# Aggregating layers 1 and 2 of a gated graph network from two float32r parts instead of one float32 matrix

## The chip, the cores and the metric

The kernel runs on one NeuronCore of a Trainium2 chip. The metric is the device time of one execution in microseconds (us). It was timed three times before the change: 287.55, 287.69 and 288.91 us, median 287.69 us. A fourth execution was taken with the hardware profiler, and every row below is from that one.

## The reference

Sixty-four graphs of 128 nodes with 128 features each. The state starts as the rectified layer norm of x, and three layers of aggregation and a GRU cell follow:

```
A = (adj != 0)                      # [64, 128, 128], about one entry in 16 is 1
h = max(layernorm(x), 0)
for i in range(3):
    m    = h @ weight[i]
    aggr = einsum('bst,bsd->btd', A, m)
    gi, gh = aggr @ w_ih.T + b_ih, h @ w_hh.T + b_hh
    r = sigmoid(gi_r + gh_r);  z = sigmoid(gi_z + gh_z)
    n = tanh(gi_n + r * gh_n)
    h = (1 - z) * n + z * h
out = x + h
```

## The kernel before, in words

**Tiling.** The graphs are worked in 16 groups of four (`PER`), each group a tile of 128 partitions by 512 columns (`COLS`). A step is one layer of one group; there are 48 steps, and `order` lists them as pairs (layer, group). Most of the list is the pattern (0, i), (1, i-1), (2, i-2); the first nine steps and the last nine are in another order. The state `h` is held turned (features on partitions), so that the gates are products with stationary weights and 512 moving columns.

**The arithmetic of a step.** The kernel aggregates the state first and multiplies by weight and w_ih in one product (`v_hi`, `v_lo`) afterwards. For the aggregation (`aggregate`, L889) the state has to stand with nodes on partitions. So TensorE transposes it (`transpose_state`, L858, four 128x128 blocks into the PSUM bank `ps_t`), ScalarE copies it to SBUF (`take_transposed`, L495, tile `nat`, L505), and TensorE multiplies each of the four blocks (stationary) with the 0/1 mask of its graph (128 moving columns) into `ps_g`, in float32 (L903). For layer 0 the source is `relu_nat`, and no transpose is in the way. ScalarE and VectorE then take `ps_g` apart into `g_hi` (L523) and `g_lo` (L697), both float32r, whose sum carries the float32 value. Every gate is three float32r products of 512 columns for each of its operands (L910 to L912: high by high, high by low, low by high), into `ps_hn`, `ps_r`, `ps_in` and `ps_z`. VectorE then does `rh` (`reset_product`, L706), `candidate_input` (L712), `difference` (L719) and `new_state` (L725); ScalarE does the sigmoids and the tanh; GpSimd multiplies by z (L393) and makes the low part of the next state (L399).

**The order of the work.** Each engine runs through slots s = 0 to 49, one step's gates a slot, in an order that is written out by hand in its function `slot`; slots 11 to 40 or so are a loop with a period of six slots. Synchronisation is by semaphores; an instruction that waits holds all that are behind it on its engine. Where a transpose and an aggregation stand is given by `transpose_slot` and `aggregate_slot` (L46, L56), and within the slot by `prepared` (L198), which sorts them into "own", "early" and "late". By these rules steps 3, 4, 6, 44, 46 and 47 have their transpose "early" in the slot just ahead of their gates (slots 2, 3, 5, 43, 45 and 46), and so in the same slot as their aggregation. The other 26 steps of layers 1 and 2 have the transpose "late" one slot before that, behind the aggregation of the step before.

On TensorE a slot s is: hidden product, transposes "early", reset products, aggregation of step s+1 ("late"), transposes "late", input product, update product. On ScalarE it is: update sigmoid of s-1, copies of "own" and "early" transposes, half of a normalisation, reset sigmoid of s (L529), `g_hi` (L523), copies of "late" transposes (L505), then `h_hi` (L569) and the tanh (L554). On VectorE (`slot`, L788) it is: statistics and mask of a coming group, squares, `difference` of s-1, `reset_product` of s, then the place called "early" (L825), `g_lo` of s+1 (L831), `new_state` of s-1, `candidate_input` of s, then the place called "late" (L842). At these places VectorE so far makes only the low part of layer 0's first three states.

Of the kernel before, what the change touches and what calls it, by code (L numbers as in the profile page):

```python
# [6 lines left out]
def gnn_residual_kernel(nc, x, adj, weight, w_ih, w_hh, b_ih, b_hh, out):  # L7
# [12 lines left out]
    f32, f32r, i32 = mybir.dt.float32, mybir.dt.float32r, mybir.dt.int32  # L20
    ALU = mybir.AluOpType
    ACT = mybir.ActivationFunctionType

    B, N, D = x.shape
    L = weight.shape[0]
    P = 128
    assert N == P and D == P and L == 3
    PER = 4
    COLS = PER * N
# [37 lines left out]
    RING = 3  # L67
# [17 lines left out]
    with ctx:  # L85
        def sb(name, shape, dt=f32):
            return ctx.enter_context(nc.sbuf_tensor(name, shape, dt))

        def sem(name):
            return ctx.enter_context(nc.semaphore(name))  # L90

        def layer_sems(name):

            return [sem(f"{name}_{l}") for l in range(L)]


        x_all = sb("x_all", [P, B * D])
        mask_all = sb("mask_all", [P, B * N])
        adj_raw = [sb(f"adj_raw{p}", [P, PER, N], i32) for p in range(2)]
        out_rows = [sb(f"out_rows{p}", [P, COLS]) for p in range(2)]  # L100
        x_squares = [sb(f"x_squares{p}", [P, COLS]) for p in range(2)]
# [21 lines left out]
        relu_nat = [sb(f"relu_nat{p}", [P, COLS]) for p in range(2)]  # L123
        relu_squares = [sb(f"relu_squares{p}", [P, COLS]) for p in range(2)]

        nat = [sb(f"nat{k}", [P, COLS]) for k in range(RING)]
        g_hi = [sb(f"g_hi{k}", [P, COLS], f32r) for k in range(RING)]
        g_lo = [sb(f"g_lo{k}", [P, COLS], f32r) for k in range(RING)]
        r_sb = [sb(f"r{k}", [P, COLS]) for k in range(RING)]
# [10 lines left out]
        def bank(name):  # L140
            return ctx.enter_context(nc.psum_tensor(name, [P, COLS], f32))

        ps_n = [bank("ps_n0"), bank("ps_n1")]
        ps_t, ps_g, ps_hn, ps_r, ps_in, ps_z = (bank(f"ps_{b}") for b in ("t", "g", "hn", "r", "in", "z"))
# [22 lines left out]
        relu_squares_made, h_squares_made, squares_ready = sem("relu_squares_made"), sem("h_squares_made"), sem("squares_ready")  # L167

        transposed = layer_sems("transposed")
        nat_done = layer_sems("nat_done")  # L170
        h_hi_done, h_lo_done = layer_sems("h_hi_done"), layer_sems("h_lo_done")
        aggregated = layer_sems("aggregated")
        g_hi_done, g_lo_done = layer_sems("g_hi_done"), layer_sems("g_lo_done")
# [24 lines left out]
        def prepared(s, it, stage, when):  # L198


            def time(n):
                if n == s:
                    return "own"
                return "early" if stage == "transpose" and aggregate_slot(n) == s else "late"

            slot_of = transpose_slot if stage == "transpose" else aggregate_slot
            return [Step(n, it) for n in range(max(s - 3, 0), min(s + 6, STEPS)) if slot_of(n) == s and time(n) == when
                    and not (stage == "transpose" and by_transfer(n))]
# [19 lines left out]
        def first_steps(s, it, lead):  # L228


            return [Step(at[(0, g)], it) for g in range(TURNED, GROUPS) if stage_slot(g, lead) == s]
# [218 lines left out]
        def _(act):  # L450
# [44 lines left out]
            def take_transposed(st):  # L495
                act.wait_ge(transposed[st.l], st.g + 1)
                if st.l == 0:

                    if st.g0 >= 2:
                        act.wait_ge(z_made[0], st.g - 1)  # L500
                    act.copy(h_hi[0][st.parity][:, :], ps_t[:, :]).then_inc(h_hi_done[0], 1)
                else:
                    for last in st.user():
                        act.wait_ge(aggregated[last.l], last.g + 1)
                    act.copy(nat[st.ring][:, :], ps_t[:, :]).then_inc(nat_done[st.l], 1)  # L505

            def first_state(st):

# [116 lines left out]
        def _(dve):  # L625
# [16 lines left out]
            def aggregate_statistics(st):  # L642

                if not st.in_loop:
                    dve.wait_ge(bn_done, st.g + 1)
                for b in range(PER):
                    ins = dve.bn_aggr(mean_var[st.parity][:, b, :], stats[st.parity][:, b, :])
                ins.then_inc(stats_done, 1)
                dve.wait_ge(stats_done, st.g + 1)
                dve.tensor_scalar(var_eps[st.parity][:, :], mean_var[st.parity][:, :, 1], EPS, None, ALU.add) \  # L650
                    .then_inc(var_done, 1)
# [36 lines left out]
            def first_state_lo(st):  # L688
                dve.wait_ge(h_hi_done[0], st.g + 1)
                if st.g0 >= 2:  # L690
                    dve.wait_ge(z_made[0], st.g - 1)
                dve.tensor_tensor(h_lo[0][st.parity][:, :], ps_t[:, :], h_hi[0][st.parity][:, :].bitcast(f32),  # L692
                                  ALU.subtract).then_inc(h_lo_done[0], 1)

            def aggregate_lo(st):
                dve.wait_ge(g_hi_done[st.l], st.g + 1)
                dve.tensor_tensor(g_lo[st.ring][:, :], ps_g[:, :], g_hi[st.ring][:, :].bitcast(f32), ALU.subtract) \  # L697
                    .then_inc(g_lo_done[st.l], 1)
# [87 lines left out]
                    .then_inc(weights_lo, 1)  # L786

            def slot(s, it):  # L788
                def first_states_lo(when):
                    for st in prepared(s, it, "transpose", when):  # L790
                        if st.l == 0:
                            first_state_lo(st)

                first_states_lo("own")
                if s == 0:
                    aggregate_statistics(EARLY[1])
                    negate_mean(EARLY[1])
                if s == 1:
                    v_part_lo(2)
                for st in prepared(s, it, "aggregate", "own"):  # L800
                    aggregate_lo(st)
                if s == 0:
                    v_part_lo(0)
                    dve.wait_ge(b_loaded, 32)
                    dve.tensor_tensor(b_rz[:, :], bi[:, 0:2], bh[:, 0:2], ALU.add).then_inc(bias_ready, 1)
                    scale(EARLY[1])
                    row_statistics(EARLY[2])
                for st in first_steps(s, it, STATISTICS):
                    row_statistics(st)
                    mask(st)  # L810
                    aggregate_statistics(st)
                for st in first_steps(s, it, NORMALISE):
                    shift(st)
                for st in first_steps(s, it, SQUARES):
                    square_rows(st)
                for st in leaving(s, it):
                    square_state(st)
                for st in gates(s - 1, it):
                    if st.n != FINAL.n:
                        difference(st)  # L820
                for st in gates(s, it):
                    reset_product(st)
                if s == FINAL.n:
                    late_residual(Step(s - 2, it))
                first_states_lo("early")  # L825
                if s == 0:
                    aggregate_statistics(EARLY[2])
                    negate_mean(EARLY[2])
                    v_part_lo(1)
                for st in prepared(s, it, "aggregate", "late"):  # L830
                    aggregate_lo(st)  # L831
                for st in gates(s - 1, it):
                    if st.n != FINAL.n:
                        new_state(st)
                for st in gates(s, it):
                    if st.n == FINAL.n:
                        final_candidate_input(st)
                    else:
                        candidate_input(st)
                if s == 0:  # L840
                    scale(EARLY[2])
                first_states_lo("late")  # L842
                if s == FINAL.n + 1:
                    final_new_state(FINAL)
                    late_residual(Step(s - 2, it))
                if s == FINAL.n + 2:
                    final_residual(FINAL)
# [4 lines left out]
        def _(pe):  # L852
# [36 lines left out]
            def aggregate(st):  # L889

                if st.l == 0:
                    rows = relu_nat[st.parity]
                    pe.wait_ge(relu_done, st.g + 1)
                    wait_for_mask(pe, st.g)
                else:
                    rows = nat[st.ring]
                    pe.wait_ge(nat_done[st.l], st.g + 1)
                last = st.before()
                if last:
                    pe.wait_ge(g_lo_done[last.l], last.g + 1)  # L900
                for b in range(PER):
                    cols = slice(b * P, (b + 1) * P)
                    ins = pe.matmul(ps_g[:, cols], rows[:, cols], mask_all[:, bass.ds(st.g * COLS + b * N, N)],  # L903
                                    start=True, stop=True)
                ins.then_inc(aggregated[st.l], 1)

            def product(ps, w_hi, w_lo, gate, a_hi, a_lo, start, stop, cols=slice(0, COLS)):
# [56 lines left out]
            for c in range(3):  # L964
                ins = pe.transpose(ps_whhT[:, c * P:(c + 1) * P], whh_nat[:, c, :], ident[:, :])
            ins.then_inc(whhT_made, 1)
            pe.wait_ge(w_loaded, 16)
            for l in range(L):
                ins = pe.transpose(ps_wT[:, l * P:(l + 1) * P], w_nat[:, l, :], ident[:, :])
            ins.then_inc(wT_made, 1)  # L970
            pe.wait_ge(wih_loaded, 16)
            for c in range(3):
                ins = pe.transpose(ps_wihT[:, c * P:(c + 1) * P], wih_nat[:, c, :], ident[:, :])
# [81 lines left out]
```

## Time and profile before

| what | value |
|---|---|
| median of three timed runs | 287.69 us |
| the profiled execution | 286.88 us |
| its span, first to last instruction | 285.1 us |
| TensorE busy with matmuls | 272.2 us (95% of the span) |
| VectorE busy | 211.3 us (74%) |
| ScalarE busy | 192.6 us (68%) |
| GpSimd busy | 154.5 us (54%) |
| mean granted TensorE clock | 0.992 of full speed |

The profiled execution is 1.78 us longer than its span, which is the launch around the instructions, and 0.81 us shorter than the median. A busy share of TensorE is not its arithmetic peak: records of matmuls overlap, so the pace is read from the distance of two starts and not from the length of a record. Record lengths of VectorE overlap a little as well: two queued instructions of 0.69 us start 0.60 us apart.

### The profile page before, as it was taken

The page shows a single profiled execution, that of the slowest core. Times are in us where ns is not written, and L with a number is a line of the kernel's source. Part 1 is how long each engine was busy: PE and PEld are TensorE (multiplying, and loading weights), DVE is VectorE, ACT ScalarE, POOL GpSimd, SP SyncE. Part 2 cuts the span into 40 slices and gives each one's busy share as a digit, 9 for nine tenths or more (in the row PEclk, how much of TensorE's full clock was granted, in tenths as well). Part 3 has the DMA queues.
Part 4 walks back from the last instruction along what each step waited for, and adds up shares of the span by engine and source line. Part 5 has one row for each costly group of instructions (what it writes and reads, how often), then busy time and mean ns, then how long its engine had stood idle before and what let it go on. Part 6 is the DMA issues. An engine that isn't in the chain of part 4 may idle for free.

```text
span 285.1 us, 5138 instructions
## 1 busy us (share of the span) xinstructions
PE 272.2 (95%) x1437; PEld 227.0 (80%) x1437; DVE 211.3 (74%) x463; ACT 192.6 (68%) x345; POOL 154.5 (54%) x130
## 2 busy tenths in 40 slices
PE   7895998999999999999999999999999999999991
PEld 7683686888888888888888888888888888888880
DVE  3968876695977877886987877788667775665575
ACT  3673885867668686867678686866877747656632
POOL 2533547365274858466464857465745756543530
PEclk9999999999999999999999999999999999999996
DMA  8392051405025163534527163533416064220023
GB/s 214 90 219 79 1 127 57 113 0 140 10 68 121 42 107 110 94 90 96 124 64 156 40 108 113 88 97 84 66 51 98 37 110 80 32 37 2 2 39 109
DMA packets 104740, 23.65 MB, mean 83 GB/s; under 512 B 83984, under 2 KB 103056, under 8 KB 104720
## 3 DMA queue, kind: packets, MB, share of 16 engines
q1 hardware_dynamic: 103920, 23.02, 37.3%
q10 hardware_dynamic: 800, 0.39, 0.5%
q8 instruction: 9, 0.15, 0.2%
q14 instruction: 11, 0.09, 0.1%
HBM read 15.80 MB, written 7.60 MB: 82 GB/s over the span
## 4 chain that ended last, share of the span: by engine, by line
PE 81%; DVE 7%; DMA 3%; issue 3%; ACT 3%; POOL 1%; SPq 1%; DVEq 0%; ACTq 0%; POOLq 0%
PE ps_g L903 14%; PE ps_r L910 7%; PE ps_r L912 7%; PE ps_r L911 7%; PE ps_z L912 7%; PE ps_z L910 7%; PE ps_z L911 7%; PE ps_t L855 5%; PE ps_hn L910 4%; PE ps_in L910 3%; PE ps_hn L912 3%; PE ps_in L911 3%; PE ps_in L912 3%; PE ps_hn L911 3%; DMA x_all<-in_x_dram 1%
## 5 line engine op out<-in xcount | busy, mean ns | idle before, releaser
L393 POOL TENSOR_TENSOR zd<-z,zd 128x512 f32<-128x512 f32 x47 | 60.1, 1279 | 48.4 <-DVE zd L719 48.1
L706 DVE SCALAR_TENSOR_TENSOR rh<-ps_hn,bh,r 128x512 f32<-128x512 f32 x48 | 36.0, 751 | 47.9 <-ACT r L529 43.4
L399 POOL TENSOR_TENSOR h_lo<-h,h_hi 128x512 fp32r<-128x512 f32 x30 | 38.9, 1297 | 44.5 <-ACT h_hi L569 44.5
L554 ACT ACTIVATE ps_n<-rh,bi 128x512 f32<-128x512 f32 x47 | 32.5, 692 | 16.0 <-DVE rh L712 16.0
L569 ACT CAST h_hi<-h 128x512 fp32r<-128x512 f32 x30 | 18.6, 622 | 34.2 <-DVE h L725 34.1
L529 ACT ACTIVATE r<-ps_r,b_rz 128x512 f32<-128x512 f32 x48 | 32.9, 686 | 10.1 <-PE ps_r L912 9.9
L719 DVE TENSOR_TENSOR zd<-h,ps_n 128x512 f32<-128x512 f32 x46 | 31.5, 684 | 10.2 <-ACT ps_n L554 7.7
L903 PEld LDWEIGHTS ps_g<-mask_all,nat 128*128 128x128 f32 x256 | 33.0, 191 | 5.3 <-ACT nat L505 3.1
L903 PE MATMUL ps_g<-mask_all,nat 128*128 128x128 f32 (+1 forms) x256 | 34.2, 276 | 1.0 <-ACT nat L505 1.0
L697 DVE TENSOR_TENSOR g_lo<-ps_g,g_hi 128x512 fp32r<-128x512 f32 x48 | 33.0, 689 | 1.9 <-ACT g_hi L523 1.7
L523 ACT CAST g_hi<-ps_g 128x512 fp32r<-128x512 f32 x48 | 28.1, 585 | 8.2 <-PE ps_g L903 8.2
L712 DVE TENSOR_TENSOR rh<-ps_in,rh 128x512 f32<-128x512 f32 x47 | 32.0, 681 | 0.0
L725 DVE TENSOR_TENSOR h<-ps_n,zd 128x512 f32<-128x512 f32 x45 | 30.7, 682 | 1.4 <-POOL zd L393 1.3
L535 ACT ACTIVATE z<-ps_z,b_rz 128x512 f32<-128x512 f32 x47 | 31.5, 670 | 0.0
L489 ACT ACTIVATE relu_nat<-x_all,minus_mean,rstd 128x128 f32<-128x128 f32 (+1 forms) x52 | 22.8, 491 | 2.4 <-DVE minus_mean L661 1.5
L420 POOL TENSOR_TENSOR x_squares<-h_squares,x_squares 128x512 f32<-128x512 f32 x13 | 16.8, 1296 | 11.7 <-DMA x_squares<-in_x_dram 11.7
L910 PE MATMUL ps_in<-g_hi,v_hi 128*128 128x512 f32 x48 | 22.9, 478 | 0.0
L386 POOL TENSOR_TENSOR rstd<-var_eps,half_power 128x4 f32<-128x4 f32 x16 | 16.5, 1031 | 9.6 <-DVE var_eps L650 9.6
L855 PE MATMUL ps_t<-ident,h 128*128 128x128 f32 x128 | 19.4, 274 | 2.0 <-DVE h L725 2.0
L910 PE MATMUL ps_hn<-h_hi,whh_hi 128*128 128x512 f32 x48 | 19.2, 400 | 1.5 <-DVE h_lo L692 1.5
L910 PE MATMUL ps_r<-h_hi,whh_hi 128*128 128x512 f32 x48 | 19.5, 406 | 0.0
L910 PE MATMUL ps_r<-g_hi,v_hi 128*128 128x512 f32 x48 | 19.0, 396 | 0.0
(117 smaller groups left out, 631.4 us busy)
## 6 DMA issues: line engine op xcount, KB each, us to landing
x_all<-in_x_dram SPq DMA_DIRECT2D x16, 256.0 KB, 3.0
adj_raw<-in_adj_dram SPq DMA_DIRECT2D x16, 256.0 KB, 3.3
x_squares<-in_x_dram SPq DMA_DIRECT2D x52, 64.0 KB, 2.3
bounce<-relu_squares SPq DMA_DIRECT2D x13, 256.0 KB, 2.0
h<-bounce SPq DMA_DIRECT2D x52, 64.0 KB, 2.6
out_dram<-x_squares SPq DMA_DIRECT2D x52, 64.0 KB, 2.0
out_dram<-out_rows SPq DMA_DIRECT2D x2, 256.0 KB, 2.5
out_dram<-relu_nat SPq DMA_DIRECT2D x1, 256.0 KB, 2.6
```

The costliest lines, as they stand in the source:

```text
L393: pool.tensor_tensor(zd[st.ring][:, :], z_sb[st.ring][:, :], zd[st.ring][:, :], ALU.mult) \
L399: pool.tensor_tensor(h_lo[st.l + 1][st.parity][:, :], state(st.l + 1, st)[:, :], h_hi[st.l + 1][st.parity][:, :].bitcast(f32), ALU.subtract) \
L529: act.activation(r_sb[st.ring][:, :], ps_r[:, :], ACT.Sigmoid, bias=b_rz[:, 0:1]).then_inc(r_done[st.l], 1)
L554: act.activation(ps_n[st.n % 2][:, :], rh[st.ring][:, :], ACT.Tanh, bias=bi[:, 2:3]).then_inc(n_done[st.l], 1)
L697: dve.tensor_tensor(g_lo[st.ring][:, :], ps_g[:, :], g_hi[st.ring][:, :].bitcast(f32), ALU.subtract) \
L706: dve.scalar_tensor_tensor(out=rh[st.ring][:, :], in0=ps_hn[:, :], scalar=bh[:, 2:3], in1=r_sb[st.ring][:, :], op0=ALU.add, op1=ALU.mult). ...
L712: dve.tensor_tensor(rh[st.ring][:, :], ps_in[:, :], rh[st.ring][:, :], ALU.add).then_inc(pre_done[st.l], 1)
L855: ins = pe.transpose(dst[:, b * P:(b + 1) * P], src[:, b * P:(b + 1) * P], ident[:, :])
L903: ins = pe.matmul(ps_g[:, cols], rows[:, cols], mask_all[:, bass.ds(st.g * COLS + b * N, N)], start=True, stop=True)
L910: pe.matmul(ps[:, cols], w_hi[:, rows], a_hi[:, cols], start=start, stop=False)
L911: pe.matmul(ps[:, cols], w_hi[:, rows], a_lo[:, cols], start=False, stop=False)
L912: return pe.matmul(ps[:, cols], w_lo[:, rows], a_hi[:, cols], start=False, stop=stop)
```

## The change

The transposed state of layers 1 and 2 is kept as two float32r tiles, `nat_hi` by ScalarE and `nat_lo` by VectorE (bank minus `nat_hi`), and each block of the aggregation becomes two accumulating float32r matmuls on the same mask. The mask tile is float32r; layer 0 reads it as float32. `nat_done`, for which TensorE waits ahead of the aggregation and ahead of the next transpose, is now raised by VectorE.

```diff
-        mask_all = sb("mask_all", [P, B * N])
+        mask_all = sb("mask_all", [P, B * N], f32r)
...
-        nat = [sb(f"nat{k}", [P, COLS]) for k in range(RING)]
+        nat_hi = [sb(f"nat_hi{k}", [P, COLS], f32r) for k in range(RING)]
+        nat_lo = [sb(f"nat_lo{k}", [P, COLS], f32r) for k in range(RING)]
...
-                    act.copy(nat[st.ring][:, :], ps_t[:, :]).then_inc(nat_done[st.l], 1)
+                    act.copy(nat_hi[st.ring][:, :], ps_t[:, :]).then_inc(nat_hi_done[st.l], 1)
...
+            def natural_lo(st):
+                dve.wait_ge(nat_hi_done[st.l], st.g + 1)
+                dve.tensor_tensor(nat_lo[st.ring][:, :], ps_t[:, :], nat_hi[st.ring][:, :].bitcast(f32), ALU.subtract) \
+                    .then_inc(nat_done[st.l], 1)
...
-                def first_states_lo(when):
+                def turned_lo(when):
                     for st in prepared(s, it, "transpose", when):
                         if st.l == 0:
                             first_state_lo(st)
+                        else:
+                            natural_lo(st)
...
                     reset_product(st)
                 if s == FINAL.n:
                     late_residual(Step(s - 2, it))
-                first_states_lo("early")
+                turned_lo("early")
...
-                first_states_lo("late")
+                turned_lo("late")
...
                 if st.l == 0:
-                    rows = relu_nat[st.parity]
+                    parts, edges = [relu_nat[st.parity]], mask_all[:, :].bitcast(f32)
...
                 else:
-                    rows = nat[st.ring]
+                    parts, edges = [nat_hi[st.ring], nat_lo[st.ring]], mask_all[:, :]
                     pe.wait_ge(nat_done[st.l], st.g + 1)
...
-                    ins = pe.matmul(ps_g[:, cols], rows[:, cols], mask_all[:, bass.ds(st.g * COLS + b * N, N)],
-                                    start=True, stop=True)
+                    for rows in parts:
+                        ins = pe.matmul(ps_g[:, cols], rows[:, cols], edges[:, bass.ds(st.g * COLS + b * N, N)],
+                                        start=rows is parts[0], stop=rows is parts[-1])
```

## Rows read from the trace of the kernel before

**Rows 1.** Critical chain from 130 us: start, length, what (one period's kinds).
```profile
134.56 0.89 PE ps_g L903 x8
135.45 0.44 PE ps_t L855 x4
135.89 0.23 PE ps_in L910
```

**Rows 2.** Groups by line and form: engine, operands, count | busy us, mean ns | idle.
```profile
L697 DVE TENSOR_TENSOR g_lo<-ps_g,g_hi 128x512 fp32r<-128x512 f32 x48 | 33.0, 689 | 1.9 <-ACT g_hi L523 1.7
L903 PEld LDWEIGHTS ps_g<-mask_all,nat 128*128 128x128 f32 x256 | 33.0, 191 | 5.3 <-ACT nat L505 3.1
L523 ACT CAST g_hi<-ps_g 128x512 fp32r<-128x512 f32 x48 | 28.1, 585 | 8.2 <-PE ps_g L903 8.2
```

**Rows 3.** Timeline, TensorE's weight loads from idle: start us, length us, engine, line.
```profile
8.09 0.20 PEld L855 LDWEIGHTS ps_t<-ident,relu_nat 128*128 128x128 f32 x2 [1.27 <-DVE relu_nat L677]
24.82 0.19 PEld L910 LDWEIGHTS ps_hn<-h_hi,whh_hi 128*128 128x128 f32 x1 [1.95 <-issue]
24.93 0.19 PEld L911 LDWEIGHTS ps_hn<-h_lo,whh_hi 128*128 128x128 f32 x1
```

**Rows 4.** Timeline, float32r matmuls of 256 columns in the last step.
```profile
276.29 0.29 PE L911 MATMUL ps_z<-h_lo,whh_hi 128*128 128x256 f32 x1
276.41 0.28 PE L912 MATMUL ps_z<-h_hi,whh_lo 128*128 128x256 f32 x1
```

**Rows 5.** Timeline, slot 2: aggregation, reset product and g_lo.
```profile
29.64 1.16 PE L903 MATMUL ps_g<-mask_all,nat 128*128 128x128 f32 x8 [0.34 <-ACT nat L505]
31.66 0.75 DVE L706 SCALAR_TENSOR_TENSOR rh<-ps_hn,bh,r 128x512 f32<-128x512 f32 x1 [0.97 <-ACT r L529]
32.33 0.68 DVE L697 TENSOR_TENSOR g_lo<-ps_g,g_hi 128x512 fp32r<-128x512 f32 x1
```

**Rows 6.** Timeline, slots 3 and 5: TensorE's aggregation, VectorE's reset product and g_lo.
```profile
36.07 1.16 PE L903 MATMUL ps_g<-mask_all,nat 128*128 128x128 f32 x8 [0.34 <-ACT nat L505]
37.45 0.75 DVE L706 SCALAR_TENSOR_TENSOR rh<-ps_hn,bh,r 128x512 f32<-128x512 f32 x1 [1.80 <-ACT r L529]
38.12 0.68 DVE L697 TENSOR_TENSOR g_lo<-ps_g,g_hi 128x512 fp32r<-128x512 f32 x1
48.07 1.16 PE L903 MATMUL ps_g<-mask_all,nat 128*128 128x128 f32 x8 [0.34 <-ACT nat L505]
48.69 0.75 DVE L706 SCALAR_TENSOR_TENSOR rh<-ps_hn,bh,r 128x512 f32<-128x512 f32 x1 [1.04 <-ACT r L529]
```

**Rows 7.** Timeline, slots 43 and 46: aggregation and reset product of each.
```profile
253.13 1.09 PE L903 MATMUL ps_g<-mask_all,nat 128*128 128x128 f32 x8
254.11 0.75 DVE L706 SCALAR_TENSOR_TENSOR rh<-ps_hn,bh,r 128x512 f32<-128x512 f32 x1 [1.46 <-ACT r L529]
269.85 1.16 PE L903 MATMUL ps_g<-mask_all,nat 128*128 128x128 f32 x8
270.76 0.75 DVE L706 SCALAR_TENSOR_TENSOR rh<-ps_hn,bh,r 128x512 f32<-128x512 f32 x1 [1.33 <-ACT r L529]
```

**Rows 8.** Timeline, one slot in mid-loop (transpose late at 135.28).
```profile
137.31 0.68 DVE L712 TENSOR_TENSOR rh<-ps_in,rh 128x512 f32<-128x512 f32 x1
139.92 1.05 PE L903 MATMUL ps_g<-mask_all,nat 128*128 x8
140.90 0.75 DVE L706 SCALAR_TENSOR_TENSOR rh<-ps_hn,bh,r 128x512 f32<-128x512 f32 x1 [0.49 <-issue]
```

**Rows 9.** Busy by windows: stretch, length, PE, PEld, DVE, ACT, POOL busy, PEclk, DMA, GB/s.
```profile
0.00:48.00 48.00, 41.05 (x202) 31.97 (x202) 34.71 (x104) 30.02 (x60) 22.48 (x25) 1.00 0.46 114
48.00:252.00 204.00, 203.93 (x1088) 172.80 (x1089) 155.94 (x324) 146.53 (x260) 121.17 (x98) 1.00 0.40 83
280.00:281.00 1.00, 0.54 (x3) 0.41 (x4) 1.00 (x4) 0.00 (x0) 0.00 (x0) 0.86 0.00 0
```

**Rows 10.** Timeline, TensorE's last wait.
```profile
280.46 0.49 PE L886 MATMUL ps_hn<-ident,h 128*128 128x128 f32 x2 [2.25 <-DVE h L755]
```

## What the change does to the time, predicted blind

> **What bounds the kernel now.** I read the busy shares first, then the busy time by windows, then the chain of waits, then the timeline. The windows show TensorE busy for 203.93 of the 204 us from 48 to 252 us, at full clock [rows 9]. The chain runs through its matmuls there without a break: the eight pieces of an aggregation take 0.89 us, the four of a transpose 0.44 us, a gate's product of 512 columns 0.23 us [rows 1]. So between 48 and 252 us a nanosecond on TensorE is a nanosecond of the result, and VectorE (155.94 us in that window) has a quarter of its time free. At both ends the order is another: there the transpose, its copy, the aggregation and the gates follow each other within a slot or two, and TensorE stands in waits for the copy [rows 5, 6].
>
> The reader should ask two questions: what an aggregation from two parts costs TensorE, and when the second part is there.
>
> **TensorE's own work.** Each of the four blocks is one float32 matmul now. The profile shows it as two loads and two matmuls (256 records for 32 aggregations of four blocks [rows 2]), so eight pairs in 0.89 us, 111 ns a pair [rows 1]. After the change there are again eight pairs, each a float32r load and a float32r matmul of 128 columns. That form has no row. Its streaming can be estimated: float32r matmuls start 120 ns apart at 256 columns [rows 4] and 233 ns at 512 [rows 1]; the line through both gives 0.44 ns a column and 6.7 ns, so 63 ns at 128 columns. [...] A float32 load of the aggregation has a record of 191 ns [rows 2], a float32r load 190 ns [rows 3]. So I take the load as the limit: 110 ns a pair, as now, and the gain on TensorE as nothing. Lower end: 57 ns (the columns alone, no fixed part), 256 x 54 ns = 13.8 us less. Upper end, by the nearest row above: a float32r matmul of 128 columns costs as much as a whole float32 one, two pairs or 222 ns; 256 x 111 ns = 28.4 us more. I take the middle value, because the load was seen directly in the same number format.
>
> The trace has its loads 0.11 us apart. [...]
>
> **The copies.** ScalarE's copy of the bank becomes a cast of the same size, as the one to `g_hi` is (585 ns) [rows 2]: nothing. VectorE gets 32 subtractions like `g_lo`, 0.69 us a record [rows 2], 0.60 us apart when queued: 19 us more busy. The mask is written as float32r by the same operations; if that is slower by as much as 0.3 us each, VectorE pays 14 times 0.3 us in the free quarter, since every mask is made slots before its use. The lower end is nothing too, and I count nothing.
>
> **The 26 steps with a "late" transpose.** The new subtraction stands at the end of VectorE's slot, behind `rh` L712, which starts at 137.31 [rows 8]. It would run from 137.91 to 138.60, while TensorE comes to that aggregation at 139.92: 1.3 us of cover, so nothing on the path. Behind it wait statistics, `difference` and the next `reset_product`, which had 0.49 us idle ahead of it [rows 8]; 0.60 us more makes it some 0.1 us late, and its users come a microsecond or more later. The idle time of the following slots (about 1.2 us each) takes it up. If that cover were gone the price would be up to 0.3 us a period of three steps, some 13 periods, 4 us.
>
> **The 6 steps with an "early" transpose.** Here the change adds a wait on the path. TensorE's aggregation waited for ScalarE's copy alone. Now it waits for VectorE's subtraction, and in VectorE's order this stands behind `reset_product` of the same slot, which waits for the reset sigmoid, which waits for the reset products that TensorE issues ahead of the aggregation. So TensorE finishes the reset products and stands until sigmoid, `rh` and subtraction are done. From the start of L706 to the start of the aggregation: 0.67 us to the next VectorE instruction (31.66 to 32.33 [rows 5]), 0.69 us of it, 0.05 us to TensorE, together 1.41 us.
>
> Slot 2: 31.66 + 1.41 = 33.07 instead of 29.64 [rows 5]: 3.43 us. Behind the new wait VectorE has `g_lo`, `new_state` and `candidate_input`. `g_lo` starts after the aggregation (1.16 us) and the cast (0.59 us, 0.05 us of hand-over): at 34.87 instead of 32.33, 2.54 us late, and with it VectorE and ScalarE.
>
> Slot 3: L706 at 37.45 + 2.54, aggregation 1.41 us later at 41.40 instead of 36.07 [rows 6]: 5.33 us late in all; `g_lo` at 43.20 instead of 38.12, 5.08 us late.
>
> Slot 5: 48.69 + 5.08 + 1.41 = 55.18 instead of 48.07 [rows 6]: 7.1 us late in all. From here TensorE has no gap that could take it back (203.93 us busy of 204 [rows 9]).
>
> Slots 43, 45, 46: 254.11 + 1.41 - 253.13 = 2.39 for the first, 270.76 + 1.41 - 269.85 = 2.32 for the last [rows 7], and the same pattern in the middle one, taken as 2.39. In between TensorE is gapless, and the sigmoid moves with it, so they add: 7.1 us.
>
> Together 14.2 us: 286.88 + 14.2 = 301.1 for the profiled execution, and as that execution was 0.81 us under the median, 301.9 for a median.
>
> **TensorE's clock.** These six waits are new idle stretches: 3.4 us beside the 0.34 us that are there [rows 5], so 3.8 us, in slot 2, and some 2.3 to 2.8 us in the others. [...] I take two falls at about 1 us: 304 us.
>
> **Rivals.**
> [...]
> (b) *Short float32r matmuls run like float32*: 304 + 28.4 = 332 us. For it: no float32r matmul under 256 columns is in the trace; against it: 256 columns already take 120 ns.
> (c) *VectorE becomes late in the loop*: its busy time per period rises by 1.2 us, and `difference` is pushed ahead of GpSimd's product. 4 to 9 us more than the forecast, 308 to 313. For it: 0.49 us idle in the densest slot; against it: over a microsecond in the two others.
> (d) *The change doesn't reach the early slots*: the subtraction is done before `reset_product` asks. Excluded by the order in VectorE's queue.
>
> **How the numbers follow.** Forecast (load-bound aggregation, six waits, some falls) 0.74, own range 299 to 310; (a) 0.07, of which 0.02 ends within 0.5% of before and 0.01 under it; (b) 0.12; (c) 0.07. A measurement of this kernel tells about 0.5%, or 1.4 us, from no change. Slower: 0.74 + 0.12 + 0.07 + 0.04 = 0.97; same 0.02; faster 0.01. The range 296 to 313 holds the forecast, (c) and the upper part of (a), and leaves (b) out.
>
> **What would show it.** Right: eight aggregation records of layers 1 and 2 still 0.11 us apart; TensorE waiting for `nat_lo` just six times, 2.3 to 3.9 us each; VectorE busy about 230 us; a distance from one mid-loop slot to the next as before. Wrong: a mid-loop aggregation well under or over 0.89 us (step on the load); a wait of TensorE in mid-loop (step on the cover); the aggregation of slot 2 starting before that slot's `rh` ends (step on the queue); a clock of 1.00 throughout (two microseconds less).

## The result, and the profile after

The change makes the kernel slower: 309.32 us median (308.43 to 312.24, four runs) against 287.62 us, ratio 1.076 with a 95% interval of 1.070 to 1.083, so 21.7 us. The profiled execution took 309.04 us, 22.2 us more than that of before.

The page of the changed kernel begins with the busy time of each engine and ends its table of slices with TensorE's clock in tenths of full speed, 7.7 us a slice:

```profile
PE 281.5 (92%) x1437; PEld 232.0 (76%) x1437; DVE 234.5 (76%) x495; ACT 190.5 (62%) x345; POOL 155.1 (50%) x130
PEclk9798797899999999999999999999999999999978
```

TensorE's share has fallen from 95 to 92% although the kernel is longer: it waits. VectorE has 32 instructions and 23 us more, as the diff says. And five of the first eight slices and the last two have lost clock, which before stood at 9 in every slice but the last (6).

What the aggregation itself costs is in the groups by line, and then in the timeline of one aggregation in mid-loop (start us, length us):

```profile
L912 PEld LDWEIGHTS ps_g<-mask_all,nat_lo 128*128 128x128 f32 x128 | 24.5, 192 | 0.7
L698 DVE TENSOR_TENSOR nat_lo<-ps_t,nat_hi 128x512 fp32r<-128x512 f32 x32 | 21.8, 681 | 0.0
136.77 0.28 PE L912 MATMUL ps_g<-mask_all,nat_hi 128*128 x1
136.88 0.27 PE L912 MATMUL ps_g<-mask_all,nat_lo 128*128 x1
136.99 0.28 PE L912 MATMUL ps_g<-mask_all,nat_hi 128*128 x1
```

A float32r load has the record of a float32 load (192 and 191 ns, [rows 2]), and the pairs start 0.11 us apart, as the float32 pairs did (0.89 us for eight, [rows 1]). TensorE's own work is the same.

The waits of TensorE, longest first, show what is new (us in total, times, longest):

```profile
PE ps_g L912 <- DVE nat_lo L698: 13.6, 7, 2.3
```

Before, ScalarE's copy was waited for, three times and 1.0 us in all. The seventh of the new waits lasts 0.23 us; the six others are the six slots with an early transpose. Slot 2 in the timeline, which answers to [rows 5]:

```profile
30.35 0.57 ACT L506 CAST nat_hi<-ps_t 128x512 fp32r<-128x512 f32 x1
32.98 0.75 DVE L712 SCALAR_TENSOR_TENSOR rh<-ps_hn,bh,r 128x512 f32<-128x512 f32 x1 [0.97 <-ACT r L530]
33.65 0.68 DVE L698 TENSOR_TENSOR nat_lo<-ps_t,nat_hi 128x512 fp32r<-128x512 f32 x1
34.39 0.33 PE L912 MATMUL ps_g<-mask_all,nat_hi 128*128 128x128 f32 x1 [2.29 <-DVE nat_lo L698]
36.15 0.69 DVE L703 TENSOR_TENSOR g_lo<-ps_g,g_hi 128x512 fp32r<-128x512 f32 x1 [1.82 <-ACT g_hi L524]
```

The high part is there at 30.92. The low part starts at 33.65, behind `rh`, and the aggregation 1.41 us after the start of `rh`. In the last of the six it is the same again, against 269.85 for that aggregation before [rows 7]:

```profile
289.23 0.75 DVE L712 SCALAR_TENSOR_TENSOR rh<-ps_hn,bh,r 128x512 f32<-128x512 f32 x1 [1.32 <-ACT r L530]
290.63 0.33 PE L912 MATMUL ps_g<-mask_all,nat_hi 128*128 128x128 f32 x1 [2.22 <-DVE nat_lo L698]
```

The idle time in brackets is 2.2 to 2.3 us in all six. In the last three slots it is a little less than the 2.4 us by which the aggregation is late, as a matmul's record runs past the start of the next (0.28 us long, 0.11 us apart, above). In slot 2 it is much less than the 3.8 us of the forecast, because there the reset products ahead of it ran at the lower clock (0.50 from 28.8 to 32.1 us) and ended later; e7 below, where they didn't, has 3.75 us.

TensorE's clock by windows (stretch, length, busy time of PE, PEld, DVE, ACT and POOL, then the granted clock):

```profile
8.00:12.00 4.00, 3.91 (x15) 3.33 (x16) 3.08 (x14) 1.20 (x3) 1.03 (x2) 0.57 0.45 131
28.50:34.00 5.50, 3.53 (x10) 2.42 (x10) 4.50 (x16) 3.82 (x7) 3.12 (x3) 0.69 0.01 3
34.00:40.00 6.00, 5.61 (x23) 4.62 (x24) 3.60 (x7) 3.34 (x6) 1.69 (x3) 0.72 0.06 24
45.00:50.00 5.00, 5.00 (x17) 3.90 (x17) 4.25 (x13) 3.04 (x6) 0.98 (x1) 0.66 0.37 106
57.00:64.00 7.00, 5.37 (x23) 4.67 (x24) 4.60 (x8) 2.71 (x6) 1.73 (x2) 0.76 0.52 115
290.00:296.00 6.00, 5.37 (x21) 4.43 (x22) 3.16 (x5) 1.80 (x3) 0.55 (x1) 0.72 0.26 44
```

These are six stretches with time at a lower level, which is 0.50 of full speed (the mean of 28.8 to 32.1 us, all of it low); a last one is in the final microseconds. Before, the only one was in the last five microseconds, from 280 us on [rows 9]. A gate's matmul of 512 columns takes 0.43 us there, against 0.23 us at full speed, as the chain of waits shows on both sides of the rise of the clock at 39 us:

```profile
38.38 0.43 PE ps_z L920
38.81 0.38 PE ps_z L921
39.19 0.23 PE ps_hn L919
```

**Where the 22.1 us are.** I compare when the same instruction starts in the two profiled executions:

| instruction | before | after | late by | added in this stretch |
|---|---|---|---|---|
| hidden product of slot 2 | 24.85 | 26.19 | 1.34 | 1.3, low clock from 8 us (in e12 without the change too) |
| aggregation in slot 2 | 29.64 | 34.39 | 4.75 | 3.4, the wait |
| aggregation in slot 3 | 36.07 | 43.94 | 7.87 | 3.1: 1.9 forecast for this wait and its chain, 1.2 clock |
| aggregation in slot 5 | 48.07 | 58.63 | 10.56 | 2.7: 1.8 forecast, 0.9 clock |
| aggregation in slot 6 | 53.70 | 65.80 | 12.1 | 1.5, low clock |
| aggregation in slot 42 | 247.60 | 261.19 | 13.6 | 1.5, in 36 slots of the loop |
| aggregation in slot 43 | 253.13 | 269.09 | 15.96 | 2.4, the wait |
| aggregation in slot 45 | 264.24 | 282.61 | 18.37 | 2.4, the wait |
| aggregation in slot 46 | 269.85 | 290.63 | 20.78 | 2.4, the wait |
| last transpose | 280.46 | 302.59 | 22.13 | 1.4, low clock |

That is 14.3 us of waits, some 6.3 us at the lower clock, 1.5 us in the loop. The split of slots 3 and 5 into wait and clock uses the forecast's terms. It is worked out, and the experiments test it.

The loop's 1.5 us begin where the cover of the subtraction has run out. One slot of the loop, to be held against [rows 8], and the latest of its aggregations:

```profile
151.27 0.68 DVE L718 TENSOR_TENSOR rh<-ps_in,rh 128x512 f32<-128x512 f32 x1
151.87 0.68 DVE L698 TENSOR_TENSOR nat_lo<-ps_t,nat_hi 128x512 fp32r<-128x512 f32 x1
152.78 0.23 PE L912 MATMUL ps_g<-mask_all,nat_hi 128*128 x1
98.43 0.32 PE L912 MATMUL ps_g<-mask_all,nat_hi 128*128 x1 [0.23 <-DVE nat_lo L698]
```

The second part is ready at 152.55, 0.23 us ahead of its aggregation, where the forecast had 1.3 us: VectorE runs 1.1 us later against TensorE than before (from `candidate_input`, L712 before and L718 now, to the aggregation are 2.61 us in [rows 8] and 1.51 us here). Four aggregations of the loop, at 98.43, 104.09, 217.76 and 228.83, start within 0.14 us of the end of their `nat_lo`, and these four starts are late by 0.7 us together. The other 0.8 us is spread in steps under 0.1 us.

### The profile page after: what moved, and what is told of

The parts are those of the page before. It is cut to its first block, busy times and chain, and to the rows that moved or that the text cites. A ratio compares the mean times of both kernels' runs of the same rounds, so it can differ in the third digit from the quotient of the medians.

```text
span 307.2 us, 5170 instructions
## 1 busy us (share of the span) xinstructions
PE 281.5 (92%) x1437; PEld 232.0 (76%) x1437; DVE 234.5 (76%) x495; ACT 190.5 (62%) x345; POOL 155.1 (50%) x130
## 4 chain that ended last, share of the span: by engine, by line
PE 81%; DVE 8%; ACT 3%; issue 2%; POOL 2%; DMA 1%; DVEq 0%; POOLq 0%; ACTq 0%
PE ps_g L912 13%; PE ps_z L920 7%; PE ps_z L919 7%; PE ps_z L921 7%; PE ps_r L920 7%; PE ps_r L919 7%; PE ps_r L921 7%; PE ps_t L863 5%; PE ps_in L919 4%; PE ps_in L920 4%; PE ps_in L921 4%; PE ps_hn L919 4%; PE ps_hn L920 3%; PE ps_hn L921 3%; DVE rh L712 2%
## 5 line engine op out<-in xcount | busy, mean ns | idle before, releaser
L712 DVE SCALAR_TENSOR_TENSOR rh<-ps_hn,bh,r 128x512 f32<-128x512 f32 x48 | 36.0, 749 | 37.0 <-ACT r L530 26.6
L912 PE MATMUL ps_g<-mask_all,nat_hi 128*128 128x128 f32 (+1 forms) x128 | 29.7, 271 | 13.6 <-DVE nat_lo L698 13.6
L912 PEld LDWEIGHTS ps_g<-mask_all,nat_hi 128*128 128x128 f32 x128 | 24.4, 191 | 19.6 <-DVE nat_lo L698 17.1
L718 DVE TENSOR_TENSOR rh<-ps_in,rh 128x512 f32<-128x512 f32 x47 | 32.0, 681 | 0.3 <-PE ps_in L921 0.3
L912 PE MATMUL ps_g<-mask_all,nat_lo 128*128 128x128 f32 (+1 forms) x128 | 30.4, 276 | 0.0
L912 PEld LDWEIGHTS ps_g<-mask_all,nat_lo 128*128 128x128 f32 x128 | 24.5, 192 | 0.7
L698 DVE TENSOR_TENSOR nat_lo<-ps_t,nat_hi 128x512 fp32r<-128x512 f32 x32 | 21.8, 681 | 0.0
L919 PE MATMUL ps_hn<-h_hi,whh_hi 128*128 128x512 f32 x48 | 20.1, 419 | 1.5 <-DVE h_lo L693 1.5
```

Source lines behind the costliest of these rows:

```text
L712: dve.scalar_tensor_tensor(out=rh[st.ring][:, :], in0=ps_hn[:, :], scalar=bh[:, 2:3], in1=r_sb[st.ring][:, :], op0=ALU.add, op1=ALU.mult). ...
L718: dve.tensor_tensor(rh[st.ring][:, :], ps_in[:, :], rh[st.ring][:, :], ALU.add).then_inc(pre_done[st.l], 1)
L912: ins = pe.matmul(ps_g[:, cols], rows[:, cols], edges[:, bass.ds(st.g * COLS + b * N, N)], start=rows is parts[0], stop=rows is parts[-1])
L919: pe.matmul(ps[:, cols], w_hi[:, rows], a_hi[:, cols], start=start, stop=False)
```

## The experiments

In the first four the two parts of the change, its new order and the clock are taken apart.

**Subtraction first (e1).** In VectorE's slot the place "early" goes ahead of `reset_product`.

```diff
+                if s > 1:
+                    turned_lo("early")
                 for st in gates(s, it):
                     reset_product(st)
...
-                turned_lo("early")
+                if s <= 1:
+                    turned_lo("early")
```

> The changed kernel with the subtraction for nat_lo ahead of reset_product in VectorE's order, in the six slots with an early transpose. Theory (the place in VectorE's queue costs 14 us, and the clock falls that these waits bring cost most of the rest): the aggregations of these slots start at most 1.7 us later than before the change (1.7, 0.7, 0.7, 0.3, 0.2, 0.7 us, 4.3 us in all), no wait of TensorE over 2 us among them, the clock holds, about 292 us. Rival (the two-part aggregation itself, or VectorE's fuller queue, costs the larger part): at least 299 us.

Measured: 294.31 us median, ratio 1.020 (1.016 to 1.023). TensorE's waits in this kernel, then two windows:

```profile
PE ps_g L915 <- DVE nat_lo L698: 3.9, 6, 1.1
24.00:60.00 36.00, 31.09 (x140) 24.24 (x141) 26.63 (x56) 22.70 (x42) 17.53 (x15) 0.86 0.27 70
60.00:250.00 190.00, 189.77 (x1006) 158.27 (x1004) 162.90 (x331) 132.72 (x241) 113.79 (x92) 1.00 0.40 83
```

The move gives back 15 us of 21.7, and the waits fall from 13.6 to 3.9 us. So the place in VectorE's queue is the main cause. The theory had 292 us and a clock that holds; but it did not hold (0.86 between 24 and 60 us), and the median is 2 us over. The clock is low from 28 to 38 us. That stretch begins ahead of the first wait for `nat_lo` (which ends at 31.23), so these waits didn't start it. The rival's 299 us is out.

**Filled waits (e2).** The wait for `g_lo` is put ahead, and then in the six slots ten float32 matmuls into `ps_g`, which the aggregation overwrites.

```diff
+                    if st.n in (3, 4, 6, 44, 46, 47) and not st.in_loop:
+                        keep_busy(10)
```

> The changed kernel with ten float32 matmuls of 128 columns (2.2 us, results overwritten) in each of the six waits of TensorE for nat_lo; the waits themselves stay. Theory (7 us beyond the six waits' 14.2 us are matmuls at the lower clock after the waits): granted clock back to 0.99 or more, 302 to 303 us. Rival (the excess is more waiting, not the clock): 309 us as the changed kernel, whatever the clock.

Measured: 303.92 us median, ratio 1.054 (1.051 to 1.058), 5.4 us less than the changed kernel though TensorE does more. The windows of this kernel:

```profile
24.00:34.00 10.00, 7.68 (x34) 6.65 (x34) 6.87 (x19) 5.00 (x9) 5.41 (x5) 0.66 0.18 52
34.00:60.00 26.00, 25.01 (x150) 21.09 (x149) 17.33 (x33) 14.31 (x27) 9.98 (x8) 1.00 0.27 65
```

After the waits of slots 3 and 5 the clock stays up, where the changed kernel lost it. In slot 2 it doesn't, since there the clock falls before the filler is reached: the transposes of slot 2 already take 1.11 us for four instead of 0.66. So the clock is part of the loss, as the theory says. But its number (302 to 303 us) was missed by all four runs (303.10 to 304.77 us), and its clock of 0.99 or more by three of them; one fall was left. Nor is all of the 5.4 us due to the filling: the profiled execution of the changed kernel lost 1.3 us to the low stretch from 8 us, ahead of every filler, and this one has no such stretch.

**The wait alone (e3).** The kernel before, with its float32 aggregation, and a subtraction of the same size at the new places.

```diff
+            def natural_lo(st):
+                dve.wait_ge(nat_hi_done[st.l], st.g + 1)
+                dve.tensor_tensor(nat_lo[st.ring][:, :], ps_t[:, :], nat[st.ring][:, :], ALU.subtract) \
+                    .then_inc(nat_done[st.l], 1)
```

> The kernel before with the float32 aggregation left as it is, plus a VectorE subtraction of the same size (ps_t minus nat) at the places of the change, which raises nat_done. Theory (the float32r aggregation is free, all of the loss is this wait and what it brings): 308 to 311 us, as the changed kernel. Rival (float32r pairs cost or save something): off by more than 2 us.

Measured: 308.55 us median, ratio 1.071 (1.068 to 1.073), 0.8 us under the changed kernel and within its interval. This half of the change has the whole loss. TensorE's waits are the same too:

```profile
PE ps_g L911 <- DVE nat_lo L698: 13.7, 7, 2.4
```

**The form alone (e4).** The two-part float32r aggregation without the subtraction.

```diff
-                    parts, edges = [nat_hi[st.ring], nat_lo[st.ring]], mask_all[:, :]
+                    parts, edges = [nat_hi[st.ring], nat_hi[st.ring]], mask_all[:, :]
```

> The changed kernel without the subtraction: nat_hi is multiplied twice, ScalarE raises nat_done (the low part is left out of the result). Theory (a float32r pair of 128 columns is bound by its weight load, 0.11 us as in float32): 287 to 288.5 us, ratio 1.00, eight pairs in 0.89 us. Rival a (columns set the pace): 275 us. Rival b (runs like float32): 316 us.

Measured: 287.44 us median, ratio 0.9987 (0.9961 to 1.0013). No difference to within 0.4%, as the theory has it. The form gives nothing and costs nothing that can be measured; both rivals are out.

**Half the columns (e5).** Is it the load that sets the pace of a pair?

```diff
+                    wide = N if len(parts) == 1 else N // 2
```

> The kernel of e4_form_only (nat_hi multiplied twice, no subtraction) with 64 instead of 128 moving columns in every float32r matmul of layers 1 and 2; the other 64 columns of each block are left out of the result. Theory (the weight load of 128 columns sets the pace of a pair): pairs still 0.11 us apart, eight in 0.85 to 0.9 us, time as e4, 287 to 288 us. Rival (columns set the pace): pairs 0.06 us apart, about 275 us.

Measured once: 289.73 us. The timeline, a whole aggregation of 64 columns, then its second to fourth pair, and the second to fourth pair of one of e4 with 128 columns:

```profile
137.42 0.97 PE L911 MATMUL ps_g<-mask_all,nat_hi 128*128 x8
137.45 0.50 PE L911 MATMUL ps_g<-mask_all,nat_hi 128*128 x3
135.05 0.50 PE L910 MATMUL ps_g<-mask_all,nat_hi 128*128 x3
```

Three pairs in 0.50 us, less the last record of 0.28, are 0.11 us apart, with 64 columns as with 128. Only the distance from the first pair to the second is shorter (0.03 us against 0.06), and with it the eight pairs. So the columns are not what a pair waits for, and the expected pace came.

As to the time, this run was 2 us over the expectation: its clock was low in the fourth to sixth slice (7.2 us each).

```profile
PEclk9998599999999999999999999999999999999998
```

Between 28 and 40 us its granted clock was 0.65, in a kernel that has no new wait at all. A single run with such a stretch can't tell 1 us.

**Float16 parts (e6).** If the load of the 4-byte parts is the limit, 2-byte parts with a shorter load should be faster. The mask is exact in either format. Layer 0 keeps float32.

```diff
-        mask_all = sb("mask_all", [P, B * N], f32r)
+        mask_all = sb("mask_all", [P, B * N], f16)
+        mask_full = [sb(f"mask_full{k}", [P, COLS]) for k in range(3)]
...
-        nat_hi = [sb(f"nat_hi{k}", [P, COLS], f32r) for k in range(RING)]
-        nat_lo = [sb(f"nat_lo{k}", [P, COLS], f32r) for k in range(RING)]
+        nat_hi = [sb(f"nat_hi{k}", [P, COLS], f16) for k in range(RING)]
+        nat_lo = [sb(f"nat_lo{k}", [P, COLS], f16) for k in range(RING)]
```

> The two parts and the mask of layers 1 and 2 in float16 instead of float32r, subtraction ahead of reset_product as in e1; layer 0 keeps float32, with its mask copied by ScalarE (16 copies of 0.6 us more). Theory (a load of 4-byte numbers takes 0.11 us, and that alone hides the fewer columns): if a float16 load is shorter, pairs come under 0.08 us apart, eight in 0.5 us, 32 x 0.35 us = 11 us less than e1: 281 to 285 us, faster than before. Rival (0.11 us is a load's time in any format): 294 us as e1. Second rival: the pairs get shorter, but VectorE's order becomes the bound in the loop: 286 to 292 us.

Measured: 288.83 us median, ratio 1.0028 (1.0002 to 1.0053); 5.5 us less than e1. The group of its loads, and its matmuls in the timeline:

```profile
L935 PEld LDWEIGHTS ps_g<-mask_all,nat_lo 128*128 128x128 f16 x128 | 12.6, 98 | 0.0
136.54 0.22 PE L935 MATMUL ps_g<-mask_all,nat_lo 128*128 x1
136.59 0.22 PE L935 MATMUL ps_g<-mask_all,nat_hi 128*128 x1
136.65 0.22 PE L935 MATMUL ps_g<-mask_all,nat_lo 128*128 x1
```

A load record of 98 ns instead of 192, and pairs 0.056 us apart instead of 0.11: with e5, where half of the columns left the pace at 0.11 us, the runs show the load of the float32r parts as the limit.

But the forecast of 281 to 285 us failed, and the second rival holds in part, as the gain is half of what the pairs give. TensorE now waits 2.9 us for `rh`, nine times in the loop, and 5.8 us for `nat_lo` where e1 had 3.9. In the timeline of VectorE and TensorE:

```profile
143.46 0.68 DVE L742 TENSOR_TENSOR zd<-h,ps_n 128x512 f32<-128x512 f32 x1
144.06 0.74 DVE L729 SCALAR_TENSOR_TENSOR rh<-ps_hn,bh,r 128x512 f32<-128x512 f32 x1
144.86 0.50 PE L942 MATMUL ps_hn<-h_hi,whh_hi 128*128 128x512 f32 x1 [0.32 <-DVE rh L729]
```

VectorE goes from one to the next without a gap, and TensorE waits for `rh` (L729, the product with the reset gate). Three steps, from one layer 0 aggregation to the next (114.66 to 130.94), took 16.3 us, where TensorE's work has become 0.8 us shorter than the 16.1 us of before.

**Where the six waits add (e7).** The reordering of e1 in slots 43, 45 and 46 alone (`if s > 40`).

> The changed kernel with the subtraction ahead of reset_product in slots 43, 45 and 46 alone. Theory (the six waits add up, each with its own price): these three waits fall from 7.1 us to about 1.2 us, and a clock fall after them goes too, 301 to 303.5 us, while slots 2, 3 and 5 are as in the changed kernel. Rival (what the first three slots lose isn't carried to the end, or the last three cost nothing): 309 us, or under 298 us.

Measured: 302.24 us median, ratio 1.047 (1.042 to 1.052), 7.1 us less than the changed kernel. The three waits are 1.5 us in all, and no low stretch follows them. The prices of the two ends add, as expected.

Slot 2 was not as in the changed kernel. Here the clock held through its reset products, and the wait has the length that was forecast for it, 3.8 us:

```profile
33.36 0.47 PE L915 MATMUL ps_g<-mask_all,nat_hi 128*128 128x128 f32 x1 [3.75 <-DVE nat_lo L698]
```

In this wait the clock fell (0.89 from 31 to 32 us, then 0.50 up to 38 us), and the aggregation itself ran at the lower level, 0.21 us a pair. From it to the aggregation of slot 3 are 10.41 us, against 6.43 before; without the forecast's 1.9 us for the wait that is 2.1 us for the clock.

The last five look for a version that beats both, and test the reading of e6.

**Statistics one slot later (e8), then the six early steps in float32 (e9).** The diff of the first, and the core of the second:

```diff
                     row_statistics(st)
-                    mask(st)
-                    aggregate_statistics(st)
+                    if s < 6:
+                        mask(st)
+                        aggregate_statistics(st)
+                if s > 6:
+                    for st in first_steps(s - 1, it, STATISTICS):
+                        mask(st)
+                        aggregate_statistics(st)
...
+                    if at_once(st):
+                        ...
+                        act.copy(nat_full[:, :], ps_t[:, :]).then_inc(nat_done[st.l], 1)
+                        return
```

> The kernel of e6 with the mask and the end of the statistics (1.0 us of VectorE, and GpSimd's power behind it) moved one slot later, out of VectorE's densest slot. Theory (in e6 VectorE's order sets the pace in the loop, 16.3 us for three steps although TensorE's own work fell from 16.1 to 15.3): the three steps take 15.4 to 15.9 us, 16 of them, 280 to 286 us. Rival (another chain than VectorE's densest slot sets the pace): 288 to 290 us as e6.

Measured: 288.31 us median, ratio 1.0008 (0.9989 to 1.0028): the rival's case. VectorE's densest slot alone did not set the pace.

> The kernel of e8 with the six steps that transpose early aggregated in float32 from ScalarE's copy, as before the change, and the other 26 in float16 parts. Theory (an early slot pays 0.7 us or more for the second part and gets 0.43 us back): 1 to 3 us under e8, with TensorE waiting for the subtraction in no early slot, and the clock at 0.99. Rival (the early slots' waits were hidden by others): the same as e8 or 1 to 2 us over it.

Measured: 286.79 us median, ratio 0.9956 (0.9938 to 0.9973), 1.5 us under e8, as the theory says. Its loop still took 16.2 us for three steps (hidden products at 137.87 and 154.03), and the timeline shows what is late next:

```profile
151.59 0.88 ACT L500 ACTIVATE relu_nat<-x_all,minus_mean,rstd 128x128 f32 x2 [0.24 <-DVE minus_mean L691]
152.38 0.67 ACT L555 ACTIVATE r<-ps_r,b_rz 128x512 f32<-128x512 f32 x1
153.13 0.75 DVE L741 SCALAR_TENSOR_TENSOR rh<-ps_hn,bh,r 128x512 f32<-128x512 f32 x1 [0.49 <-issue]
154.03 0.47 PE L961 MATMUL ps_hn<-h_hi,whh_hi 128*128 128x512 f32 x1
```

The reset sigmoid stands behind half a normalisation, `rh` behind the sigmoid, the hidden product behind `rh`.

**The reset sigmoid ahead (e11).**

```diff
+                if s > 6:
+                    for st in gates(s, it):
+                        reset_gate(st)
                 for st in first_steps(s, it, NORMALISE):
                     normalise(st, 0)
```

> The kernel of e9 with ScalarE's reset sigmoid ahead of the half normalisation and the cast of the transferred state in its slot, from slot 7 on. Theory (in e9 TensorE's hidden product waits for rh, which waits for a reset sigmoid that stands behind 0.6 to 0.9 us of other ScalarE work; three steps still take 16.1 us against 15.3 us of TensorE work): two such waits a period go, three steps take 15.3 to 15.8 us, 278 to 284 us. Rival (the next wait is as late): 286 to 287 us.

Measured: 284.40 us median, ratio 0.987 (0.985 to 0.989): faster than the kernel before by 1.3%, though just above the expected 278 to 284 us. Three steps take 15.8 us, the upper end of the forecast, from one aggregation of layer 0 to the next:

```profile
143.94 1.05 PE L958 MATMUL ps_g<-mask_full,relu_nat 128*128 128x128 f32 x8
159.73 1.05 PE L958 MATMUL ps_g<-mask_full,relu_nat 128*128 128x128 f32 x8
```

So half a microsecond of the 0.8 us that float16 frees on TensorE is still lost; to which order was not traced.

**The same two moves in the kernel before (e10, e12).**

> The kernel before the change with nothing but that move of mask and statistics. Theory (TensorE is the bound there, gapless from 48 to 252 us): no difference, 287.3 to 288.3 us. Rival (VectorE's dense slot already costs something before the change): 1 us or more faster.

Measured: 287.99 us median, ratio 1.0001 (0.9983 to 1.0018).

> The kernel before the change with that move of the reset sigmoid alone. Theory (TensorE is the bound there and gapless): 287.3 to 288.3 us, no difference. Rival (the move is worth something by itself): 1 us or more faster.

Measured: 288.13 us median, ratio 0.9996 (0.9979 to 1.0013). Neither move is worth anything by itself where TensorE is gapless (the two together were not run on the kernel before). So the gain of e11 belongs to the float16 parts; the moves only let it through.

The profiled execution of e12 shows one thing more. Up to slot 6 this kernel is the kernel before, and yet its clock was low twice in that part:

```profile
8.00:12.00 4.00, 4.00 (x16) 3.52 (x17) 2.93 (x13) 1.31 (x3) 0.98 (x1) 0.57 0.45 131
28.00:32.00 4.00, 3.56 (x11) 2.98 (x12) 3.84 (x14) 3.09 (x6) 1.27 (x1) 0.57 0.00 0
```

The first two low stretches of the changed kernel lie in the same places (0.57 from 8 to 12 us, 0.69 from 28.5 to 34 us). The hidden product of slot 2 started at 26.06 here, 1.2 us later than in the profiled execution before, as in the changed kernel with its 1.3 us. e10 has the second stretch as well (0.50 from 28 to 32 us). So neither stretch needs the change.

## Why the prediction was right, and where it was not

It said 304 us with a range of 296 to 313; measured were 309.3. Point by point:

- **The aggregation is load-bound, gain nothing.** Right: 0.11 us a pair in the trace, 287.44 us for the form alone (e4), still 0.11 us with half of the columns (e5), 0.056 us with a 2-byte load (e6). The forecast had little to go by: load records of 191 and 190 ns [rows 2, 3], and two loads of a gate that start 0.11 us apart from idle [rows 3]. That the load sets the pace was the author's estimate from these, and such a distance from idle is not always the pace: in slot 2 of e6 the first two float16 loads start 0.01 us apart (31.47 and 31.48 us), the pairs 0.056 us. It was the runs that left no rival. The lower end of the range, 8 us under 304, would need 256 float32r pairs 31 ns closer together than 0.11 us, which no run shows.
- **The wait in VectorE's queue.** Right in place and size. The forecast had 1.41 us from the start of `rh` to the aggregation; it is 1.40 or 1.41 us in all six slots. The sum of 14.2 us against 14.3 us in the table rests in part on these same terms; free of them are slot 2 (3.43 against 3.41) and the last three (7.1 against 7.2). e3 shows that this half of the change has the loss, e1 that the place in the queue has most of it, e7 that the prices add.
- **The clock.** No run shows the term in the sum, two falls at about 1 us; it was the author's estimate, and mis-sized: the low stretches cost some 6.3 us. About 5.0 us of it came after the new waits: the stretches behind the waits of slots 2, 3, 5 and 46 cost 1.2, 0.9, 1.5 and 1.4 us. The 1.3 us from 8 us are not the change's, as e12 shows: the profiled execution of the kernel before happened to be one without that stretch. The stretch from 28.5 us isn't the change's either, and it cost nothing here, since the wait of slot 2 took it up. In e7, where it was absent, a fall within that wait cost 2.1 us. So four falls followed six waits, at 0.9 to 1.5 us each.
- **The 26 late steps.** This term was mis-sized as well: the prediction counted 0, with 4 us as the price without cover; 1.5 us came. Its sum took the start of `candidate_input` from the trace of before, though the added subtractions shift it by 1.1 us against TensorE, so the cover was 0.23 us and not 1.3. One wait of TensorE in mid-loop (0.23 us) is the very sign that it had named for this step. The four late aggregations explain 0.7 us; the other 0.8 us isn't traced to a cause.
- **The rivals.** (a), the columns setting the pace of a pair, is out by e4 and e5, (b) by e4. Of (c), VectorE late in the loop, the mechanism was there but the price was 1.5 us and not 4 to 9. The measured 309.3 us lies in the range of (c) and in that of the forecast, so the time alone could not tell them apart. As soon as TensorE gets faster (e6), VectorE's lateness takes a good part of the gain.

## What to carry to other kernels

Before a matmul is split into parts of a cheaper format, look at what its weight loads take: here, with 128 moving columns, float32r parts loaded as slowly as float32 (192 and 191 ns a record, pairs 0.11 us apart in both) and gained nothing, float16 parts took half (98 ns, 0.056 us). A signal that moves to another engine inherits that engine's queue: here 0.7 us of subtraction delayed the aggregation by 1.8 to 3.4 us each time, since it stood behind an instruction that waited for TensorE's own previous products. With the subtraction ahead of that instruction 15 of the 21.7 us came back. And when the work of the bound engine gets shorter by some tenths of a microsecond, look for as much slack in the orders of the other engines: here float16 freed 0.8 us of TensorE in three steps of 16.1 us, which still took 16.3 us in e6 and 15.8 us in e11.

## What the runs showed of the hardware

TensorE's clock fell to 0.50 of full speed in or after some waits and not others: in the changed kernel behind the waits of slots 2, 3, 5 and 46, but not behind those of slots 43 and 45, of 2.22 us like the others. In e2, with matmuls whose results are thrown away in these waits, the falls of slots 3, 5 and 46 were absent. And e3, with the same waits as the changed kernel, has no fall behind that of slot 3.

The clock also fell without any new wait. e5, e10 and e12 have a low stretch at 26 to 37 us (granted clock 0.65 from 28 to 40 us in e5, 0.50 and 0.57 from 28 to 32 us in e10 and e12), and e12 one from 8 us (0.57 up to 12 us), though e10 and e12 are the kernel before in that part. The profiled execution of e12 had a mean clock of 0.984 and a span of 287.0 us, against 0.992 and 285.1 us before the change. What decides whether such a stretch comes stays open. A comparison of this kernel under 1% therefore needs many runs.
